# A gate row per expert, spread over partitions: by a matmul, or by DMA through DRAM

### What is the reference?

```python
shared = jax.nn.silu(xf @ Ws_up) @ Ws_down
aff = xf @ centroids.T
_, idx = jax.lax.top_k(aff + expert_biases, 8)
w = jax.nn.sigmoid(jnp.take_along_axis(aff, idx, axis=1))
w = w / (jnp.sum(w, axis=-1, keepdims=True) + 1e-08)
cw = jnp.zeros((T, E), dtype=x.dtype).at[jnp.arange(T)[:, None], idx].add(w)
h = jax.nn.silu(jnp.einsum('td,edf->etf', xf, W_up))     # 64 experts, f = 64
y = jnp.einsum('etf,efd->etd', h, W_down)
routed = jnp.einsum('etd,te->td', y, cw)
return (shared + routed).reshape(B, S, D)
```

### What does the change do?

The gates stay in fp32. CWT shrinks to the 64 experts' rows; after each batch it is stored in a DRAM tensor `gd`. In the expert stage SyncE issues two transfers for each pair, each reading one gate row of 512 tokens and writing it to 64 partitions of a buffer; eight such buffers (GB) form a ring. VectorE multiplies SU by GB, both in SBUF. The matmul, the matrix PICKW and the two VectorE operations that split the gates into halves are gone.

```diff
             with sp.Fori(0, B) as b:
...
+                sp.wait_ge(sem["cwt"], nth(b))
+                sp.dma_start(gd[:, bass.ds(b * N, N)], CWT[:, bass.ds(b * N, N)]).then_inc(sem["gd_w"], 16)
+
+            sp.wait_ge(sem["gd_w"], 16 * B)
+            sp.wait_ge(sem["og1"], nth(0, B - 1))
+            sp.wait_ge(sem["cst"], nth(0, B - 1))
+            sp.wait_ge(sem["ot1"], nth(0, B - 1))
+
+            def load_gates(n, first):
+                for p in range(PAIRS):
+                    if p >= GBS or not first:
+                        sp.wait_ge(sem["hf"], nth_free(n * UN0, p - GBS if p >= GBS else p - GBS - 1))
+                    for i in range(2):
+                        sp.dma_start(GB[p % GBS][64 * i:64 * i + 64, :],
+                                     gd[2 * p + i:2 * p + i + 1, bass.ds(n * TB, TB)].partition_broadcast(64)
+                                     ).then_inc(sem[f"gb{p % GBS}"], 16)
+
+            load_gates(0, True)
+            with sp.Fori(0, NT - 1) as i:
+                load_gates(i + 1, False)
...
-                tt(BI[:], SIG[:], WS[:, 2, :].unsqueeze(2).to_broadcast([P, SB, E0]), ALU.mult).then_inc(sem["route"], 1)
-                dve.wait_ge(sem["route"], nth(b * 9, 7))
-                cp(CS[:, :, 0:E0], BI[:]).then_inc(sem["route"], 1)
-                dve.wait_ge(sem["route"], nth(b * 9, 8))
-                tt(CS[:, :, E0:2 * E0], BI[:], CS[:, :, 0:E0], ALU.subtract).then_inc(sem["cs"], 1)
+                tt(CS[:, :, 0:E0], SIG[:], WS[:, 2, :].unsqueeze(2).to_broadcast([P, SB, E0]), ALU.mult).then_inc(sem["cs"], 1)
...
                     if p < PAIRS:
-                        dve.wait_ge(sem["bc"], nth_free(n * PAIRS, p))
-                        tt(HF[p % 3][:], SU[p % 2][:], bank(3 + p % 2), ALU.mult).then_inc(sem["hf"], 1)
+                        dve.wait_ge(sem[f"gb{p % GBS}"], (n * (PAIRS // GBS) + (p // GBS + 1)) * 32)
+                        tt(HF[p % 3][:], SU[p % 2][:], GB[p % GBS][:], ALU.mult).then_inc(sem["hf"], 1)
...
-                fn(CWT[:, bass.ds(b * N, N)], PD[:], copy).then_inc(sem["cwt"], 1)
+                fn(CWT[:, bass.ds(b * N, N)], PD[0:E0, :], copy).then_inc(sem["cwt"], 1)
...
                     mm3(bank(p % 3)[0:M, :], (WUH[:, c], WUL[:, c]), (xh, xl), True, True).then_inc(sem["up"], 1)
-                    if p < PAIRS:
-                        pe.wait_ge(sem["hf"], nth_free(n * UN0, p - 2 if p >= 2 else p - 3))
-                        mm(bank(3 + p % 2), PICKW[:, 2 * p:2 * p + 2, :].rearrange("p e f -> p (e f)"),
-                           CWT[:, tok], start=True, stop=True).then_inc(sem["bc"], 1)
```

More of the change, by code:

```diff
@@ L29, in shape_constants @@
     sin_t = np.tile(np.concatenate([-sin, sin], 1).T, (heads, 1))
-    k = np.arange(P)
     return {
@@ L34, in shape_constants @@
         "c_ident": np.eye(P, dtype=np.float32),
-        "c_pick64": (k[:, None] % 64 == np.arange(64)[None, :]).astype(np.float32),
         "c_pick8": (np.arange(16)[:, None] % 8 == np.arange(8)[None, :]).astype(np.float32),
@@ L64, in build_program @@
     WCH = 4
+    GBS = 8
     MAXIMA = 2 * 4 * HG * (N // TB)
@@ L82, in build_program @@
         names = """
-        passed rec den_in rd_w x_rest p_in pickw od_half0 od_half1 ot_in xfp w_in c_in x_in qqd ph_w lr m_w m_r out_s w2_in  wz_h wz_l x_var x_std xn z_var
+        passed rec den_in rd_w x_rest p_in od_half0 od_half1 ot_in xfp w_in c_in x_in qqd ph_w lr m_w m_r out_s w2_in  wz_h wz_l x_var x_std xn z_var
         z_std z xt xf xth xtl zt zf zth ztl aff sig bi cs cst cwt qp qs qa qb qr v1p v2p vb1 vb2 v1
         v2 g0p g1p g0 g1 lkt lk kvp kv st tb att ot0 ot1 og0 og1 yp y y_var y_std yn yw yb xr wu_h
-        wu_l wd_h wd_l up bc silu hf hi lo down yt ytp d_x e_var e_std exn ext exf exth extl lg
+        wu_l wd_h wd_l up silu hf hi lo gd_w down yt ytp d_x e_var e_std exn ext exf exth extl lg
         shift ex gs gt pp pf ph pl vp ve va sc exq av osb mx red neg mhi l_zero gss gstp pj w1_h
@@ L90, in build_program @@
         """.split()
+        names += [f"gb{i}" for i in range(GBS)]
         sem = {n: ctx.enter_context(nc.semaphore("s_" + n)) for n in names}
@@ L133, in build_program @@
         IDN = sb("keep", "IDN", [P, P])
-        PICK64 = sb("keep", "PICK64", [P, 64], R32)
         PICK8 = sb("keep", "PICK8", [16, 8], R32)
@@ L142, in build_program @@
         RS = sb("keep", "RS", [P, SB])
-        STAGE = sb("keep", "STAGE", [P, 64 + 8])
+        STAGE = sb("keep", "STAGE", [P, 8])
         WUL_RAW = nc.alloc_sbuf_tensor_at("WUL_RAW", [P, E0 * 64 + 64], F32, offset=place["ffn0_lo"][0])
@@ L151, in build_program @@
         WDH = sb("ffn0_hi", "WDH", [P, UN0, D], R32)
-        CWT = sb("gates", "CWT", [P, T], R32)
+        CWT = sb("gates", "CWT", [E0, T])
         SU = [sb("work", f"SU{i}", [P, TB]) for i in range(2)]
@@ L158, in build_program @@
         YF = sb("work", "YF", [P, TB])
-        PICKW = sb("work", "PICKW", [P, E0, 64], R32)
+        GB = [sb("work", f"GB{i}", [P, TB]) for i in range(GBS)]
         XN = sb("attn0", "XN", [P, SB, D])
@@ L185, in build_program @@
         CUT = sb(w, "CUT", [P, SB, E0])
-        CS = sb(w, "CS", [P, SB, 2 * E0], R32)
+        CS = sb(w, "CS", [P, SB, 2 * E0])
         TOP8 = sb(w, "TOP8", [P, SB, 8])
@@ L262, in build_program @@
         FIN = sb("ffn1x", "FIN", [P, 4, D])
+        gd = nc.dram_tensor("gd", [E0, T], F32)
         phd = nc.dram_tensor("phd", [NG * 32, N], F32)
@@ L327, in build_program @@
             (BIAS[:], a["bias"]),
-            (COS[:], a["c_cos"]), (SIN[:], a["c_sin"]), (STAGE[:, 0:64], a["c_pick64"]),
-            (STAGE[0:16, 64:72], a["c_pick8"]), (BVB[:], a["bv0"].partition_broadcast(P)),
+            (COS[:], a["c_cos"]), (SIN[:], a["c_sin"]),
+            (STAGE[0:16, :], a["c_pick8"]), (BVB[:], a["bv0"].partition_broadcast(P)),
             (BOB[:], a["bo0"].partition_broadcast(P)), (L2W[:], a["ln2_w"].partition_broadcast(P)),
@@ L486, in _ @@
             split_x(B - 1)
[L488 to L494, removed]
             pool.wait_ge(sem["d_x"], nth_free(0, NT - 1))
@@ L648, in batch @@
                 last.then_inc(sem["route"], 1)
-                dve.wait_ge(sem["route"], nth(b * 9, 0))
+                dve.wait_ge(sem["route"], nth(b * 7, 0))
                 dve.sem_inc(sem["passed"], 1)
@@ L654, in batch @@
                 last.then_inc(sem["route"], 1)
-                dve.wait_ge(sem["route"], nth(b * 9, 1))
+                dve.wait_ge(sem["route"], nth(b * 7, 1))
                 tt(CUT[:], CUT[:], BI[:], ALU.not_equal).then_inc(sem["route"], 1)
-                dve.wait_ge(sem["route"], nth(b * 9, 2))
+                dve.wait_ge(sem["route"], nth(b * 7, 2))
                 tt(SIG[:], SIG[:], CUT[:], ALU.mult).then_inc(sem["route"], 1)
-                dve.wait_ge(sem["route"], nth(b * 9, 3))
+                dve.wait_ge(sem["route"], nth(b * 7, 3))
                 nc.vector.tensor_reduce(WS[:, 0, :], SIG[:], AX.X, ALU.add).then_inc(sem["route"], 1)
-                dve.wait_ge(sem["route"], nth(b * 9, 4))
+                dve.wait_ge(sem["route"], nth(b * 7, 4))
                 ts(WS[:, 1, :], WS[:, 0, :], 1e-8, None, ALU.add).then_inc(sem["route"], 1)
-                dve.wait_ge(sem["route"], nth(b * 9, 5))
+                dve.wait_ge(sem["route"], nth(b * 7, 5))
                 nc.vector.reciprocal(WS[:, 2, :], WS[:, 1, :]).then_inc(sem["route"], 1)
-                dve.wait_ge(sem["route"], nth(b * 9, 6))
-                tt(BI[:], SIG[:], WS[:, 2, :].unsqueeze(2).to_broadcast([P, SB, E0]), ALU.mult).then_inc(sem["route"], 1)
-                dve.wait_ge(sem["route"], nth(b * 9, 7))
-                cp(CS[:, :, 0:E0], BI[:]).then_inc(sem["route"], 1)
-                dve.wait_ge(sem["route"], nth(b * 9, 8))
-                tt(CS[:, :, E0:2 * E0], BI[:], CS[:, :, 0:E0], ALU.subtract).then_inc(sem["cs"], 1)
+                dve.wait_ge(sem["route"], nth(b * 7, 6))
+                tt(CS[:, :, 0:E0], SIG[:], WS[:, 2, :].unsqueeze(2).to_broadcast([P, SB, E0]), ALU.mult).then_inc(sem["cs"], 1)
                 for h, (ot, g, pt) in enumerate((("ot0", "g0", PB), ("ot1", "g1", PC))):
@@ L704, in _ @@
             dve.wait_ge(sem["c_in"], 16 * len(consts))
-            cp(PICK64[:], STAGE[:, 0:64])
-            cp(PICK8[:], STAGE[0:16, 64:72])
+            cp(PICK8[:], STAGE[0:16, :])
             cp(WZH[:], WZR[:]).then_inc(sem["wz_h"], 1)
             nc.vector.memset(AT[:], 0.0)
+            nc.vector.memset(CS[:, :, E0:2 * E0], 0.0)
             dve.wait_ge(sem["wz_h"], nth())
@@ L1084, in _ @@
         def _(pe):
-            for name in ("up", "bc", "down", "sc", "mx", "h1", "h0", "bg", "dn1"):
+            for name in ("up", "down", "sc", "mx", "h1", "h0", "bg", "dn1"):
                 pe.sem_inc(sem[name], CREDIT)
@@ L1165, in batch @@
                 for s in range(SB):
-                    last = tr(PD[:, P * s:P * s + P], CS[:, s, :].bitcast(F32), IDN[:])
```

(10 more changed lines are left out.)

### What did one profiled run look like?

One profiled execution on the slowest core, in us unless ns is written; L12 is line 12 of the kernel. 1 busy time (PEld: TensorE's weight loads), 2 busy tenths in 40 slices (PEclk: granted clock), 3 DMA queues, 4 the chain that ended last, 5 costly groups with the idle time before them and its releaser, 6 DMA issues.

```text
span 1880.8 us, 29767 instructions
## 1 busy us (share of the span) xinstructions
PE 1754.2 (93%) x8296; PEld 1148.5 (61%) x8296; DVE 1510.5 (80%) x2853; ACT 1077.8 (57%) x1458; POOL 110.0 (6%) x68
## 2 busy tenths in 40 slices
PE   5677699999999956999999999999999999999999
PEld 3555478888888845455555555555555546777776
DVE  6787788888888876888888888888888847888887
ACT  2323367777776743266666666666666675545554
POOL 0221200000000032300000000000000000000000
PEclk8877899999999976699999999999999999999999
DMA  6000000000000031000000000000100001001000
GB/s 184 3 0 3 3 4 1 0 0 0 0 0 0 0 109 68 18 30 30 29 29 28 23 24 20 29 29 29 29 29 29 30 13 25 21 22 26 22 18 17
DMA packets 48169, 45.98 MB, mean 24 GB/s; under 512 B 26656, under 2 KB 37232, under 8 KB 47744
## 3 DMA queue, kind: packets, MB, share of 16 engines
q1 hardware_dynamic: 48128, 45.49, 8.1%
HBM read 29.40 MB, written 15.47 MB: 24 GB/s over the span
## 4 chain that ended last, share of the span: by engine, by line
PE 58%; DVE 1%; DMA 0%; ACT 0%; issue 0%; DVEq 0%; SPq 0%; ACTq 0%
PE PD L1289 14%; PE PC L1303 11%; PE PA L1276 7%; PE PB L1276 6%; PE PD L1303 4%; PE PC L320 2%; PE PC L322 2%; PE PC L321 2%; PE PB L320 2%; PE PA L320 2%; PE PA L322 2%; PE PB L321 1%; PE PB L322 1%; PE PA L321 1%; DVE MX L844 1%; PE PD L1380 1%
## 5 line engine op out<-in xcount | busy, mean ns | idle before, releaser
L844 DVE TENSOR_REDUCE MX<-PC 128x1 f32<-128x512 f32 x704 | 459.5, 683 | 104.3 <-PE PC L1303 104.3
L1033 ACT ACTIVATE EX<-PA 128x1024 f32<-128x1024 f32 x256 | 262.4, 1025 | 284.3 <-PE PA L1276 255.9
L1303 PE MATMUL PC<-R,L 96*128 96x512 f32 x704 | 296.8, 447 | 2.2 <-ACT GTT L1025 2.0
L1289 PE MATMUL PD<-EX,VA 128*32 128x512 f32 x2048 | 273.6, 606 | 0.6 <-ACT EX L1033 0.6
L1033 ACT ACTIVATE EX<-PB 128x1024 f32<-128x1024 f32 x256 | 260.5, 1018 | 0.2 <-PE PB L1276 0.2
L1303 PEld LDWEIGHTS PC<-R,L 96*128 96x128 f32 x704 | 128.6, 193 | 181.5 <-DVE MX L844 162.8
L844 DVE TENSOR_REDUCE MX<-PD 128x1 f32<-128x512 f32 x320 | 217.9, 681 | 19.0 <-PE PD L1303 19.0
L726 DVE TENSOR_TENSOR HL<-HF,HH 128x512 fp32r<-128x512 f32 (+1 forms) x264 | 180.6, 685 | 1.0 <-ACT HH L983 0.2
L1073 ACT ACTIVATE S<-PA,COL 128x512 f32<-128x512 f32 x128 | 88.2, 689 | 148.3 <-PE PA L322 148.1
L983 ACT ACTIVATE HH<-HF 128x512 fp32r<-128x512 f32 (+1 forms) x264 | 164.3, 623 | 8.1 <-DVE HF L746 8.1
L1276 PE MATMUL PA<-R,L 104*128 104x512 f32 x512 | 163.7, 401 | 0.0
(11 more groups left out here) (258 smaller groups left out, 2892.0 us busy)
## 6 DMA issues: line engine op xcount, KB each, us to landing
od<-OSB SPq DMA_DIRECT2D x32, 256.0 KB, 2.0
R<-phd SPq DMA_DIRECT2D x32, 128.0 KB
L<-phd SPq DMA_DIRECT2D x128, 32.0 KB
WUL_RAW<-in_w_up SPq DMA_DIRECT2D x1, 2080.0 KB, 10.5
X<-in_x SPq DMA_DIRECT2D x4, 512.0 KB, 7.1
W1R<-in_w SPq DMA_DIRECT2D x2, 1024.0 KB, 6.7
phd<-PH SPq DMA_DIRECT2D x4, 512.0 KB, 2.7
pld<-PL SPq DMA_DIRECT2D x4, 512.0 KB, 3.5
```

Of the source, the lines that this page charges most:

```text
L844: nc.vector.tensor_reduce(MX[gp][:, half, j, c4, h:h + 1], mb, AX.X, ALU.max).then_inc(sem["red"], 1)
L1033: fn(EX1[(2 * k + pair) % 4][:], (PA, PB)[pair][:], ACT.Exp, scale=SCALE).then_inc(sem["exq"], 1)
L1289: last = mm(bank(7)[32 * j:32 * j + 32, :], VA[par][:, kc, j, :], EX1[(2 * k + j // 2) % 4][:, TB * (j % 2):TB * (j % 2) + TB], start=(kc ...
L1303: mm(mb, L[gp][0:MR, j, P * c:P * c + P], R[gp][0:MR, TB * h:TB * h + TB], start=True, stop=True).then_inc(sem["mx"], 1)
```

### What were the times without the change?

| | |
|---|---|
| time, median of 3 runs (lowest to highest) | 1882.69 us (1880.67 to 1883.31) |
| profiled execution, span | 1880.8 us |
| its own time | within the three runs above |
| busy: PE, DVE, ACT, POOL | 93%, 80%, 57%, 6% |
| SiLU of a unit, L996 ACT | 599 ns mean |
| high half, L983 ACT | 623 ns mean |
| DMA, mean over the span | 24 GB/s |

### Faster or slower?

New time over old: 0.9834, so faster.

| | before | after |
|---|---|---|
| time, median (lowest to highest) | 1882.1 us (1880.67 to 1883.31) | 1850.78 us (1849.35 to 1852.78) |
| profiled execution, span | 1880.8 us | 1847.5 us |
| ratio, 95% interval | | 0.9834 (0.982 to 0.9848) |

The kernel became 31.3 us faster. The windows of after that answer to the earlier trace rows, and its page's line for the new transfers, come next. The columns of the windows are those of the earlier trace rows; the line of the page has KB of one transfer and the median time from issue to landing.

What follows compares the result with a forecast made beforehand. TensorE was taken to set the pace in the seven later tiles: 49 us saved, less a few for waits at tile turns, plus perhaps 2 or 3 us from dropped VectorE operations, from about 1882 us to 1835 us, between 1822 and 1862.

Steps and rivals of the forecast that it cites:

- The seventh matmul, 49 us: Seven later expert tiles: one of seven TensorE matmuls goes in 32 of 33 units, 7 x 32 x 0.22 = 49 us.
- The new pace of 1.39 us for a unit: Later tiles: a unit falls from 1.604 to about 1.39 us, TensorE wanting 1.36 and VectorE 1.30; 49 us over 231 units.
- the two rubbing on one another: Later tiles: TensorE at 1.36 us and VectorE at 1.30 us a unit hinder each other, giving about 1.39 us.
- the turned sums: Old unit of 1.604 us on TensorE: seven matmuls 0.22 us apart, with a little for the turned sums.
- 128 rows of 2 KB in 1.39 us are 189 GB/s, and the initial loads reached 240: Added gate transfers: they must keep up at 189 GB/s; initial loads' 240 GB/s was taken to show they can.
- The ring is eight units deep, so latency hides: Gate buffers: eight units of ring, about 11 us, hide the transfers' latency.
- Two issues at 0.34 us each fit in a unit: Gate transfers' issue: two per unit at 0.34 us each fit in the 1.39 us unit.
- The way to the other side: Gate transfers: repeated one-row reads at most 150 GB/s, unit 1.75 us, time 1916 us; slower was given 0.10.
- The first tile and the dropped VectorE operations: First tile, 67 us, waits for weights' halves and gains little; two VectorE operations dropped per batch may give 2 or 3 us.

### Why was the prediction partly right?

**The main cause, in two parts.** The change takes one of seven matmuls from TensorE, which was the engine that set the pace. With the gate transfers left out after the first tile the kernel took 1831.65 us, 50 us less than before; 48.9 us of that lie in the seven later tiles and are what the missing matmul is worth. The transfers as written give 19 us of it back, which leaves 1850.78 us. They read one row 64 times over, successive rows lie 16 KB apart in DRAM, and so the DMA engines bring 170 GB/s where the kernel asks for 183. With the same transfers from rows 2 KB apart, and all of the computation done, it took 1829.68 us.

**The seventh matmul, 49 us: right.** The forecast took seven tiles of 32 matmuls at 0.22 us each. With the transfers out of the way seven tiles went from 369.7 to 320.8 us, 48.9 us less.

**The new pace of 1.39 us for a unit: the right number from the wrong reason, and not reached.** The forecast gave TensorE 1.36 us, six matmuls of 0.227, VectorE 1.30, and laid the rest to the two rubbing on one another. Without transfers in the later tiles a unit did take 1.389 us (320.8 us over 7 x 33), but TensorE alone accounts for it: it was busy without a gap, with 441 matmuls in 100 us, and the six for each of 33 units with the four that turn a tile's sums make 202 for a tile, 45.8 us, 1.388 for a unit. The forecast had named the turned sums for the old pace and left them out of the new one; that the rubbing it put in their place came to the same 0.03 us was luck. In the changed kernel a unit took 1.49 us over 270 us of the later tiles.

**"128 rows of 2 KB in 1.39 us are 189 GB/s, and the initial loads reached 240": the step that failed.** It took a rate from other transfers, most of which read other rows for each partition, and carried it over to one row read 64 times, with the next row 16 KB on. The measured rate was 170 GB/s with the DMA engines 89% busy. The initial loads say what the engines can move; they say nothing of the access pattern. This step is the whole miss: without the loss the kernel would have come out 3 to 5 us below the forecast 1835 us (1831.65 and 1829.68 us), with it 16 above. The time stayed inside the forecast's range because that reached up to 1862 us, not because this loss was in the sum.

**"The ring is eight units deep, so latency hides": true of latency, and no help.** A transfer landed 6.2 us after its issue, which the ring's eleven would cover. But a ring hides latency, not a rate that is too low. By the traces, gates landed in the median 6.4 us before VectorE took them when rows lay 2 KB apart, and 0.4 us before in the changed kernel, where SyncE had fallen 3.5 us behind the freeing of its buffers. The first of the later tiles still ran at 46.0 us out of the lead that was gathered in the slow first tile, the next took 47.6 us, and then the lead was gone: the other five took 47.7 to 51.4.

**"Two issues at 0.34 us each fit in a unit": true, but only just.** An issue took at least 0.47 us here, and with the loop around them two took 1.36 to 1.38 us, where a pair has 1.44. That sufficed when the rows lay 2 KB apart (1829.68 us). With the slow rows the issues were drawn out to 1.53 us for a pair, so no room was left to catch up. One transfer of 128 partitions in place of two left the time the same, 1831.05 against 1830.27 us, but these two kernels read different rows that were not slow, so they do not show what fewer issues would have been worth in the changed kernel.

**The way to the other side: the right place, an incomplete mechanism and too large a price.** It had repeated reads of one row run at no more than 150 GB/s, a figure that no row gave, and the time at 1916 us. Repeated reads of a row of the input x, with the next row 2 KB on, kept up at 183 GB/s with the DMA engines 59% busy (1829.78 us). Different rows 16 KB apart kept up too, at 84% (1829.34 us). Only both together fell short: 170 GB/s in gd, 163 in x. The distance does the greater part: it raised the time of a DMA engine for each MB from 55 us (rows of x) to 73 (rows of gd) when a transfer read 64 different rows, while repetition alone left it at 51, and both together made 83 in gd and 88 in x. So the change lost part of its gain in the place that was named, and stayed faster.

**The first tile and the dropped VectorE operations: about right.** The first tile was to gain little and the dropped operations 2 or 3 us; the first tile's sums were copied out 3.9 us earlier in all. The two shares were not told apart.

That the reads meet in one part of the memory, when one row is read 64 times and the next lies 16 KB further, is an argument from these runs. No run shows which part of the memory it is. The Trainium skill's page "DMA: Bandwidth & Descriptors", section "Latency and other measured facts", reports for copies between DRAM tensors 207 GB/s with rows 512 KiB apart, 164 with 2 MiB, 103 with 4 MiB and 214 when the 4 MiB were padded by 4 KiB, and calls its explanation, the aliasing of memory channels, an inference. No run here used such distances, or a padded one; here 16 KB sufficed when each row was also read 64 times. Whether that is by the distance as such or by its being a power of two stays open.

### What carries over to other kernels?

When a matmul is replaced by DMA traffic, ask whether the rate can be sustained, not only whether the latency is hidden, and take the rate from transfers with the same access pattern: how often a row is read, and how far the next one lies. Lay out a scratch tensor in DRAM in the order in which it will be read back. Here this one step took the kernel from 1850.78 to 1829.68 us with transfers of the same number, size and destination. Count the whole loop that issues the transfers, not the issue alone, and leave it some room.

### What did the runs show of the hardware?

- The DMA engines' busy share is no measure of bytes moved: 88.7% of them went with 51.02 MB in 300 us from rows 16 KB apart, and 59.6% with 54.84 MB from rows 2 KB apart, each row read 64 times in both.
- A row of half the length took well over half the time: 126 us of an engine for each MB with rows of 1 KB, 83 with rows of 2 KB, starting at the same places 16 KB apart, each row read 64 times.
- The issue of a transfer on SyncE is drawn out when the rows are slow to read: 468 ns at least in either layout of the gates, but up to 1368 ns with rows 16 KB apart and 722 with rows 2 KB apart.
- VectorE's multiplication took 688 ns with one operand in PSUM and 691 ns with both in SBUF, and neither it nor the matmuls grew slower beside 183 GB/s of writes to SBUF: the seven later tiles took 320.8 us without transfers and 321.0 us (292.8 to 613.8) with gd laid out by tiles.
